# Counting the positive entries of a sparse matrix in bytes on ScalarE and VectorE instead of with TensorE, and writing out all loops, in a two-layer graph kernel

## The chip, the cores and the metric

One core of a Trainium2 chip. The metric is the device time of one execution in microseconds (us). Five engines work side by side, each with its own program: TensorE (PE; its weight loads are listed as PEld), VectorE (DVE), ScalarE (ACT), GpSimd (POOL) and SyncE (SP), which here only starts transfers. They meet through semaphores. Measured differences on this kernel under 0.2% can't be told from none.

## What is computed

`x` has 8192 rows of 256 floats, `adj` is 8192 x 8192 floats, 99.8% of them zero and the others between 0.05 and 1; all are in fp32. Cut to what matters:

```python
h = relu(layernorm(x))
x = x + relu(adj @ (max(sign(h), 0) @ sign(weight).T))         # layer 1
h = relu(layernorm(x))
head = (adj > 0) / max(sqrt(sum((adj > 0) ** 2, axis=-1)), 1e-12)
inc = adj + head                                               # layer 2
x = x + (inc @ h) / sum(inc, axis=-1)
```

The number of positive entries in a row of `adj` is needed once for each row: its inverse root is what `head` adds to each positive entry. The kernel gets that number during layer 1, when it reads `adj` the first time.

## The kernel before

**Tiling.** The host packs `adj` so that one load of 512 KB holds the transposed entries of 256 columns of `adj` for 512 of its rows: 128 partitions x (2 x 512) floats. That is a *batch*. 32 batches make a *group* (512 rows of the result, four tiles of 128), and 16 groups a layer, so each layer reads all of `adj`, 268 MB. Loads go through `adj_ring`, eight slots, issued by SP (`load_adj`, line 180) in the order of batches. SP waits for each slot: in layer 1 until `lo` of the batch eight back has been made (`lo_ready`, lines 198 and 202), in layer 2 until `inc` has.

**Stage 0** (lines 187 to 194, 240 to 245, 404 to 419, 584 to 616) makes max(sign(h), 0) @ sign(weight).T for all rows and leaves it in `feats[:, :, D:2D]`. Two further columns of `feats` hold ones, so the matmuls over `adj` give row sums too.

**Layer 1, `split1` and `batch1`.** fp32 precision comes from two parts of each float. ScalarE copies the batch into `hi` (rounded to fp32r, line 250), VectorE takes `lo = adj - hi` (line 428). TensorE takes 128 columns of `hi` at a time as weights and 258 columns of `feats` as the moving side: 8 matmuls on `hi` (line 628) and 8 on `lo` (line 640) a batch, summed over the group in four PSUM banks. `hi` and `lo` have four buffers each; ScalarE's hi of a batch waits for TensorE to have finished the batch four back (`parts_free`, line 249).

**The count.** VectorE also writes `masks = adj > 0` as bf16 ones and zeros (line 425), and in every odd batch TensorE takes the masks of two batches, 16 pieces of 128 columns, as weights against two columns of ones (line 634). That sum lands in column D+2 of the same PSUM bank. The masks lie in `inc_ring`, which layer 1 doesn't use otherwise.

**The chain of a group.** Two sets of four banks alternate, so the end of group g-1 is worked off during group g, in pieces put between batches. On VectorE: `sum_up` at batch 3 (line 440: relu of the product plus x; line 443 copies the row sums and the count out of PSUM), LayerNorm statistics at 6 and 8 (448), `take_radicands` at 10, `invert_roots` at 15, `take_degree` at 16, and `h_low` at 28 (496), once a group. On ScalarE: the square roots at batch 13 (254), relu of the normed rows at 18, 20, 22, 24 (258), the inverse roots turned into a row and stored at 23 (272), `h_high` at 26 (263) with the store of x, the store of h_lo at 30, the load of the next x at the group's end. TensorE transposes the inverse roots after batch 20 (646) and waits for `acc_free` at a group's start. In the last group of layer 1 ScalarE also loads h_lo back into `feats` in pieces of 1 MB (289).

**Layer 2, `make_inc` and `batch2`.** VectorE makes `inc = adj + (adj > 0) * inverse root` in two steps for each half batch (lines 530 and 539), ScalarE hi of it (346), GpSimd lo (232), TensorE 8 matmuls on hi and 4 on lo with 512 columns (677, 683). `finish2` divides and adds x. The first `inc` waits for `parts_free` (line 534), since its place held the masks.

**Loops.** Each engine's program is a loop over pairs of groups with the pair's batches written out. For TensorE in layer 1, lines 657 to 661: groups 0 and 1 are written out, then a loop of seven rounds.

Of the kernel before, what the change touches and what calls it, by code (L numbers as in the profile page):

```python
# [23 lines left out]
BF16 = mybir.dt.bfloat16  # L24

# [6 lines left out]
PARTS = 4  # L32
INCS = 2
# [5 lines left out]
def two_layers(nc, x, x_t, adj_p, w_t, out):  # L39
# [22 lines left out]
    with ExitStack() as ctx:  # L62
# [36 lines left out]
        masks = inc[:].rearrange("p s e -> p (s e)").bitcast(BF16).rearrange("p (s e) -> p s e", s=PARTS)  # L99
# [18 lines left out]
        mask_ready = sem("mask_ready")  # L118
# [52 lines left out]

        def landed(g, b):
            return 16 * (g * LOADS + b // SLOTS + 1)

        @block.sync
        def _(sp):
            sp.dma_start(w_raw, wt_v).then_inc(w_in, 16)

            def load_adj(g, b):
                sp.dma_start(adj[:, b % SLOTS, :], adj_p[bass.ds((g * NB + b) * P, P), :]  # L180
                             ).then_inc(adj_in[b % SLOTS], 16)

            def load_xt(c, q):
                sp.dma_start(xt_buf[q].rearrange("p (k e) -> p k e", k=KD),
                             xt_v[:, :, bass.ds(c * GW, GW)]).then_inc(xt_in[q], 16)
# [5 lines left out]
            with sp.Fori(1, G // XTS) as i:  # L191
# [5 lines left out]
            for b in range(SLOTS, NB):  # L197
                sp.wait_ge(lo_ready, b - SLOTS + 1)
                load_adj(0, b)
            with sp.Fori(1, G) as g:  # L200
                for b in range(NB):
                    sp.wait_ge(lo_ready, g * NB + b - SLOTS + 1)
                    load_adj(g, b)

            for b in range(NB):
                if b < SLOTS:
                    sp.wait_ge(lo_ready, K1 + b - SLOTS + 1)
# [3 lines left out]
            with sp.Fori(1, G) as g:  # L211
                for b in range(NB):
                    sp.wait_ge(inc_ready, JB * (g * NB + b - SLOTS + 1))
                    load_adj(g, b)

        @block.gpsimd
        def _(pool):
# [11 lines left out]
            with pool.Fori(0, K1 // PARTS) as n:  # L229
# [6 lines left out]
        def _(act):  # L236
# [3 lines left out]
            with act.Fori(0, G // 2) as i:  # L240
# [85 lines left out]
            load_x(1, 1)  # L326
            group1(0, 0, chain=False)
            group1(1, 1, first_chain=True)
            with act.Fori(1, G // 2 - 1) as i:
                for q in range(2):  # L330
                    group1(2 * i + q, q)
# [59 lines left out]
            with act.Fori(1, G // 2 - 1) as i:  # L391
# [10 lines left out]
        def _(dve):  # L402

            def make_binary(c, rounds, q):
                dve.wait_ge(xt_in[q], 16 * rounds)
                dve.wait_ge(mean_ready, c + 1)
                if not isinstance(c, int) or c >= 2:
# [8 lines left out]
            with dve.Fori(1, G // XTS) as i:  # L416
# [19 lines left out]
            def sum_up(c, q):  # L436
                dve.wait_ge(parts_free, PARTS + (c + 1) * NB)
                dve.wait_ge(x_in, 16 * (c + 1))
# [60 lines left out]
            def group1(g, q, chain=True, first_chain=False):  # L499
                c, cq = g - 1, 1 - q  # L500
                for b in range(NB):
                    split1(g, b)
                    if chain:
                        if b == 3:
                            sum_up(c, cq)
                        if b in (6, 8):
                            take_stats(c, cq, range(b - 6, b - 4))
                        if b == 10:
# [10 lines left out]
            with dve.Fori(1, G // 2) as i:  # L519
                for q in range(2):  # L520
                    group1(2 * i + q, q)

            def make_inc(g, b, q, first=False):
# [9 lines left out]
                if first and b < INCS:  # L533
                    dve.wait_ge(parts_free, PARTS + K1 - 2 + 2 * b)
# [40 lines left out]
            with dve.Fori(1, G // 2) as i:  # L575
# [5 lines left out]
        def _(pe):  # L581
# [9 lines left out]
            def products(c, q):  # L591
                pe.wait_ge(binary_ready, c + 1)
                if not isinstance(c, int) or c >= 2:
# [15 lines left out]
            with pe.Fori(1, G // XTS - 1) as i:  # L609
# [12 lines left out]
            def batch1(g, b, q):  # L622
# [24 lines left out]

            def group1(g, q, chain=True, reuse=True):
# [3 lines left out]
                for b in range(NB):  # L652
                    batch1(g, b, q)
# [5 lines left out]
            with pe.Fori(1, G // 2) as i:  # L659
                for q in range(2):  # L660
                    group1(2 * i + q, q)

# [45 lines left out]
            with pe.Fori(0, G // 2 - 1) as i:  # L708
# [25 lines left out]
```

## Time and profile before

| | us |
|---|---|
| median of three runs (lowest, highest) | 2679.02 (2677.35, 2680.66) |
| the profiled execution: its own time | 2677.25 |
| its span, first to last instruction | 2675.3 |
| TensorE's matmuls busy / weight loads busy | 2617.6 / 2306.5 |
| VectorE / ScalarE / GpSimd busy | 2319.3 / 1179.5 / 1234.0 |
| mean granted clock of TensorE, share of full | 0.991 |
| HBM read and written | 574.36 MB, 24.67 MB |

The profile is of one execution. Stage 0 takes the first 55 us, layer 1 lasts to about 1211 us, layer 2 to the end. Busy time of an engine is the union of its instructions' records; a matmul's recorded length is longer than its step from start to start, since matmuls overlap. "Idle before" is the time an engine sat idle before an instruction, and "<-" names what ended it; "issue" means that no semaphore in the profile explains it.

### The profile page before, as it was taken

To read this page: it belongs to the slowest core of one execution; us is meant where nothing else is said; L and a number is where in the kernel's file an instruction comes from. 1 tells how busy PE (TensorE), PEld (TensorE's weight loads), DVE (VectorE), ACT (ScalarE), POOL (GpSimd) and SP (SyncE) were. 2 spreads that over 40 slices of the span, in tenths; PEclk is the share of its full clock that TensorE was granted. 3 is DMA by queue.
4 is the path that set the end of the run, shared out by engine and by line. 5 is a ranking of instruction groups with operands and counts; after the bars stand their busy time and mean duration, and the time that the engine had idled before them with its cause. 6 is when DMAs were issued, how large, how long until landed. Compare 5 with 4: busy or idle time off the path is not lost.

```text
span 2675.3 us, 53550 instructions
## 1 busy us (share of the span) xinstructions
PE 2617.6 (98%) x18768; PEld 2306.5 (86%) x18768; DVE 2319.3 (87%) x3520; ACT 1179.5 (44%) x1187; POOL 1234.0 (46%) x524
## 2 busy tenths in 40 slices
PE   8999999999999999998999999999999999999999
PEld 5999999999999999996888788888887887888887
DVE  4888988898888788889988889888898898889886
ACT  3455545454545454553433334343343333433333
POOL 0000000000000000006988888888888888888886
PEclk9999999999999999999999999999999999999999
DMA  7788878787878788796666656665666666665652
GB/s 241 248 264 266 263 238 267 232 267 249 268 239 267 244 264 265 230 336 227 213 212 196 204 192 212 199 204 189 208 207 200 199 199 203 200 204 196 205 195 97
DMA packets 204266, 602.46 MB, mean 225 GB/s; under 512 B 18368, under 2 KB 66816, under 8 KB 204032
## 3 DMA queue, kind: packets, MB, share of 16 engines
q1 hardware_dynamic: 152080, 545.59, 62.1%
q10 hardware_dynamic: 51952, 53.52, 6.1%
q8 instruction: 176, 2.88, 0.4%
q14 instruction: 58, 0.48, 0.1%
HBM read 574.36 MB, written 24.67 MB: 224 GB/s over the span
## 4 chain that ended last, share of the span: by engine, by line
PE 53%; issue 46%; POOL 1%; DVE 0%; ACT 0%; POOLq 0%; DVEq 0%
PE ps L677 35%; PE ps L683 17%; POOL lo_ring L232 1%; PE ps L692 1%; DVE x_group L546 0%; ACT h_group L352 0%; DVEq L62 0%; POOLq L231 0%; POOLq L229 0%; POOL averaging L218 0%; POOL feats L220 0%; POOL norm_columns L223 0%; PE ps L646 0%; POOL identity L224 0%; POOL identity L226 0%
## 5 line engine op out<-in xcount | busy, mean ns | idle before, releaser
L232 POOL TENSOR_TENSOR lo_ring<-inc_ring,hi_ring 128x1024 fp32r<-128x1024 f32 x512 | 1232.8, 2410 | 1425.8 <-ACT hi_ring L346 1424.4
L677 PE MATMUL ps<-hi_ring,feats 128*128 128x512 f32 x4096 | 1040.4, 396 | 10.6 <-ACT hi_ring L346 5.0
L677 PEld LDWEIGHTS ps<-hi_ring,feats 128*128 128x128 f32 x4096 | 769.8, 188 | 196.5 <-issue 10.0
L346 ACT ACTIVATE hi_ring<-inc_ring 128x1024 fp32r<-128x1024 f32 x512 | 543.5, 1062 | 881.2 <-PE ps L683 567.2
L250 ACT ACTIVATE hi_ring<-adj_ring 128x1024 fp32r<-128x1024 f32 x512 | 542.5, 1061 | 544.9 <-PE ps L640 524.5
L539 DVE TENSOR_TENSOR inc_ring<-adj_ring,ps 128x512 f32<-128x512 f32 x1024 | 657.4, 683 | 104.6 <-POOL lo_ring L232 103.1
L530 DVE SCALAR_TENSOR_TENSOR ps<-adj_ring,ps 128x512 f32<-128x512 f32 x1024 | 659.1, 689 | 17.9 <-issue 15.4
L428 DVE TENSOR_TENSOR lo_ring<-adj_ring,hi_ring 128x1024 fp32r<-128x1024 f32 x512 | 624.1, 1219 | 11.4 <-ACT hi_ring L250 11.4
L628 PE MATMUL ps<-feats,hi_ring 128*128 128x258 f32 x4096 | 582.9, 285 | 33.1 <-DVE sums L443 14.8
L640 PE MATMUL ps<-feats,lo_ring 128*128 128x258 f32 x4096 | 601.1, 289 | 0.0
L628 PEld LDWEIGHTS ps<-feats,hi_ring 128*128 128x128 f32 x4096 | 533.5, 192 | 34.7 <-issue 33.6
L683 PE MATMUL ps<-lo_ring,feats 128*128 128x512 f32 x2048 | 558.1, 394 | 0.7 <-POOL lo_ring L232 0.7
L640 PEld LDWEIGHTS ps<-feats,lo_ring 128*128 128x128 f32 x4096 | 529.3, 191 | 0.2 <-DVE lo_ring L428 0.2
L425 DVE TENSOR_SCALAR inc_ring<-adj_ring 128x1024 bf16<-128x1024 f32 x512 | 353.1, 690 | 146.4 <-PE ps L640 142.8
L683 PEld LDWEIGHTS ps<-lo_ring,feats 128*128 128x128 f32 x2048 | 385.0, 188 | 90.4 <-POOL lo_ring L232 1.5
L634 PE MATMUL ps<-ones,inc_ring 128*128 128x2 bf16 x4096 | 141.6, 164 | 0.0
L634 PEld LDWEIGHTS ps<-ones,inc_ring 128*128 128x128 bf16 x4096 | 119.3, 96 | 11.6
L546 DVE SCALAR_TENSOR_TENSOR x_group<-ps,inv_degree,x_group 128x256 f32<-128x256 f32 x64 | 26.6, 478 | 36.5 <-PE ps L692 36.5
L258 ACT ACTIVATE h_group<-x_group,ln_shift,inv_root 128x256 f32<-128x256 f32 x64 | 37.5, 586 | 0.0
L243 ACT ACTIVATE feats<-ps 128x1024 f32 x16 | 16.4, 1025 | 31.0 <-PE ps L597 31.0
L409 DVE TENSOR_TENSOR h_group<-inc_ring,ps 128x1024 bf16<-128x1024 f32 x8 | 9.8, 1221 | 19.0 <-PE ps L587 19.0
L448 DVE BATCH_NORM_STATS2 bn_parts<-x_group 128x6 f32<-128x256 f32 x64 | 23.9, 415 | 0.0
(48 smaller groups left out, 264.8 us busy)
## 6 DMA issues: line engine op xcount, KB each, us to landing
adj_ring<-adj_packed SPq DMA_DIRECT2D x1024, 512.0 KB, 4.3
x_group<-x ACTq DMA_DIRECT2D x16, 512.0 KB, 8.6
x_scratch<-x_group ACTq DMA_DIRECT2D x16, 512.0 KB, 6.4
x_group<-x_scratch ACTq DMA_DIRECT2D x16, 512.0 KB, 5.0
out<-x_group ACTq DMA_DIRECT2D x16, 512.0 KB, 5.4
hlo_scratch<-h_lo ACTq DMA_DIRECT2D x15, 512.0 KB, 5.7
feats<-hlo_scratch ACTq DMA_DIRECT2D x7, 1024.0 KB, 8.4
inc_ring<-x_t SPq DMA_DIRECT2D x8, 512.0 KB, 3.9
```

Of the source, the lines that this page charges most:

```text
L232: nc.gpsimd.tensor_tensor(lo[:, s, :], inc[:, s % INCS, :], hi[:, s, :].bitcast(F32), ALU.subtract).then_inc(lo_ready, 1)
L250: nc.scalar.activation(hi[:, b % PARTS, :], adj[:, b % SLOTS, :], ACT.Copy).then_inc(hi_ready, 1)
L346: nc.scalar.activation(hi[:, b % PARTS, :], inc[:, b % INCS, :], ACT.Copy).then_inc(hi_ready, 1)
L425: nc.vector.tensor_scalar(masks[:, b % PARTS, :], adj[:, b % SLOTS, :], 0.0, None, ALU.is_gt).then_inc(mask_ready, 1)
L428: nc.vector.tensor_tensor(lo[:, b % PARTS, :], adj[:, b % SLOTS, :], hi[:, b % PARTS, :].bitcast(F32), ALU.subtract).then_inc(lo_ready, 1)
L530: nc.vector.scalar_tensor_tensor(out=u_ps[:, j, :], in0=adj[:, b % SLOTS, tiles[j]], scalar=0.0, in1=norm_ps(q), op0=ALU.is_gt, op1=ALU.mu ...
L539: nc.vector.tensor_tensor(inc[:, b % INCS, tiles[j]], adj[:, b % SLOTS, tiles[j]], u_ps[:, j, :], ALU.add).then_inc(inc_ready, 1)
L628: mm(acc1(q, t, 0, D + 2), hi[:, b % PARTS, at:at + P], feats[:, JB * b + j, D:ROW], start=b == 0 and j == 0, stop=False, skip_group_check ...
L634: mm(acc1(q, t % TILES, D + 2, D + 4), masks[:, s % PARTS, t * P:(t + 1) * P], ones[:], start=False, stop=False, skip_group_check=True)
L640: ins = mm(acc1(q, t, 0, D + 2), lo[:, b % PARTS, at:at + P], feats[:, JB * b + j, D:ROW], start=False, stop=False, skip_group_check=True)
L677: mm(acc2_t(q, f), feats[:, JB * b + j, at:at + P], hi[:, b % PARTS, j * GW:(j + 1) * GW], start=b == 0 and j == 0 and part == 0, stop=Fal ...
L683: ins = mm(acc2_t(q, f), feats[:, JB * b + j, f * P:(f + 1) * P], lo[:, b % PARTS, j * GW:(j + 1) * GW], start=False, stop=False, skip_gro ...
```

## The change

- TensorE has no mask matmuls in a batch any more. Instead masks are bytes: ScalarE writes them with Sign in 24 of a group's 32 batches (those whose number isn't a multiple of 4), right after hi; VectorE writes them with `is_gt` in 7 batches, and for batch 0 writes the mask straight into the group's counter (`begin_count`).
- Four byte masks (`MASKS`) lie in one half of `inc_ring`. VectorE adds each to a counter of bytes, two bytes at a time as 16-bit words (`count`, one batch late). At most 32 ones meet in a byte, so no byte runs over.
- Once a group VectorE adds the counter's two halves into bf16 (`fold`), and TensorE sums it over the partitions with four matmuls (`add_counts`) ahead of batch 2 of the next group, into the bank where the count stood before.
- A slot of `adj_ring` is now free when lo, ScalarE's mask and, for batch 0, the begun count are done. A sign waits for the count four batches back; `sum_up` waits for the new matmuls too (`nnz_ready`).
- `sum_up` moves from batch 3 to 5, the statistics from 6 and 8 to 7 and 9, the radicands from 10 to 11.
- ScalarE waits for all binary tiles of stage 0 before group 0.
- Every `Fori` loop on the five engines becomes a Python loop, so the programs are straight code.

The core of the diff (the other loops change in the same way):

```diff
-        masks = inc[:].rearrange("p s e -> p (s e)").bitcast(BF16).rearrange("p (s e) -> p s e", s=PARTS)
+        masks = inc[:, 0, :].bitcast(U8).rearrange("p (s e) -> p s e", s=MASKS)
+        counts = inc[:, 1, 0:GW].bitcast(U8).rearrange("p (s e) -> p s e", s=2)
+        folded = inc[:, 1, GW:GW + GW // 2].bitcast(BF16)
...
+        def masked_by_act(b):
+            return b % 4 != 0
...
+            def slot_free1(k):
+                sp.wait_ge(lo_ready, k + 1)
+                if masked_by_act(k % NB):
+                    sp.wait_ge(act_masked, act_masks(k // NB, k % NB))
+                if k % NB == 0:
+                    sp.wait_ge(counted, k + 1)
+
+            for k in range(SLOTS, K1):
+                slot_free1(k - SLOTS)
+                load_adj(k // NB, k % NB)
...
                 nc.scalar.activation(hi[:, b % PARTS, :], adj[:, b % SLOTS, :], ACT.Copy).then_inc(hi_ready, 1)
+                if masked_by_act(b):
+                    if g * NB + b >= MASKS:
+                        act.wait_ge(counted, g * NB + b + 1 - MASKS)
+                    nc.scalar.activation(masks[:, b % MASKS, :], adj[:, b % SLOTS, :], ACT.Sign
+                                         ).then_inc(act_masked, 1)
...
+            act.wait_ge(binary_ready, G)
             group1(0, 0, chain=False)
...
                 dve.wait_ge(adj_in[b % SLOTS], landed(g, b))
-                dve.wait_ge(parts_free, k + 2 - b % 2)
-                nc.vector.tensor_scalar(masks[:, b % PARTS, :], adj[:, b % SLOTS, :], 0.0, None,
-                                        ALU.is_gt).then_inc(mask_ready, 1)
+                if b and not masked_by_act(b):
+                    dve.wait_ge(counted, k + 1 - MASKS)
+                    nc.vector.tensor_scalar(masks[:, b % MASKS, :], adj[:, b % SLOTS, :], 0.0, None,
+                                            ALU.is_gt).then_inc(dve_masked, 1)
...
+            def begin_count(g):
+                if g > 1:
+                    dve.wait_ge(fold_ready, g - 1)
+                nc.vector.tensor_scalar(counts[:, g % 2, :], adj[:, 0, :], 0.0, None,
+                                        ALU.is_gt).then_inc(counted, 1)
+
+            def count(g, b):
+                k = g * NB + b
+                if masked_by_act(b):
+                    dve.wait_ge(act_masked, act_masks(g, b))
+                else:
+                    dve.wait_ge(dve_masked, dve_masks(g, b))
+                dve.wait_ge(counted, k)
+                total = counts[:, g % 2, :].bitcast(U16)
+                nc.vector.tensor_tensor(total, total, masks[:, b % MASKS, :].bitcast(U16),
+                                        ALU.add).then_inc(counted, 1)
+
+            def fold(g):
+                dve.wait_ge(counted, (g + 1) * NB)
+                if g:
+                    dve.wait_ge(nnz_ready, g)
+                nc.vector.tensor_tensor(folded, counts[:, g % 2, 0:GW], counts[:, g % 2, GW:BATCH],
+                                        ALU.add).then_inc(fold_ready, 1)
...
                     split1(g, b)
+                    if b > 1:
+                        count(g, b - 1)
+                    elif b == 0:
+                        if g:
+                            count(g - 1, NB - 1)
+                        begin_count(g)
+                        if g:
+                            fold(g - 1)
                     if chain:
-                        if b == 3:
+                        if b == 5:
                             sum_up(c, cq)
...
+            count(G - 1, NB - 1)
+            fold(G - 1)
...
-                if b % 2:
-                    pe.wait_ge(mask_ready, k + 1)
-                    for s in (b - 1, b):
-                        for t in range(JB * TILES):
-                            mm(acc1(q, t % TILES, D + 2, D + 4), masks[:, s % PARTS, t * P:(t + 1) * P],
-                               ones[:], start=False, stop=False, skip_group_check=True)
...
+            def add_counts(c, q):
+                pe.wait_ge(fold_ready, c + 1)
+                for t in range(TILES):
+                    ins = mm(acc1(q, t, D + 2, D + 4), folded[:, t * P:(t + 1) * P], ones[:],
+                             start=False, stop=False, skip_group_check=True)
+                ins.then_inc(nnz_ready, 1)
...
                 for b in range(NB):
+                    if g and b == 2:
+                        add_counts(g - 1, 1 - q)
                     batch1(g, b, q)
...
-            with pe.Fori(1, G // 2) as i:
+            for i in range(1, G // 2):
                 for q in range(2):
                     group1(2 * i + q, q)
```

## Rows read from the trace of the kernel before

**Rows 1.** The page: span and busy times of the engines.
```profile
span 2675.3 us, 53550 instructions
PE 2617.6 (98%) x18768; PEld 2306.5 (86%) x18768; DVE 2319.3 (87%) x3520; ACT 1179.5 (44%) x1187; POOL 1234.0 (46%) x524
```

**Rows 2.** Table of stretches: bounds, us, busy per engine, clock, DMA share, GB/s.
```profile
259.30:328.70 69.40, 69.40 (x771) 68.68 (x770) 62.39 (x88) 37.21 (x39) 0.00 (x0) 1.00 0.81 268
...
1132.40:1211.50 79.10, 76.92 (x851) 75.50 (x849) 66.87 (x94) 36.95 (x40) 0.00 (x0) 1.00 0.96 342
```

**Rows 3.** Waits from 300 to 1200 us: total us, times, longest; SP's queue last.
```profile
ACT hi_ring L250 <- PE ps L640: 413.1, 363, 7.8
...
PEld ps L628 <- issue: 27.4, 6, 5.2
...
SPq L180 <- DVE lo_ring L428: 690.2, 395, 10.0
```

**Rows 4.** Timeline of two batches in group 5: start, us, engine, line.
```profile
462.80 1.06 ACT L250 ACTIVATE hi_ring<-adj_ring 128x1024 fp32r<-128x1024 f32 x1 [0.41 <-PE ps L640]
463.41 1.22 DVE L428 TENSOR_TENSOR lo_ring<-adj_ring,hi_ring 128x1024 fp32r<-128x1024 f32 x1
...
464.52 1.11 PE L628 MATMUL ps<-feats,hi_ring 128*128 128x258 f32 x8
464.55 0.69 DVE L425 TENSOR_SCALAR inc_ring<-adj_ring 128x1024 bf16<-128x1024 f32 x1
464.72 1.06 ACT L250 ACTIVATE hi_ring<-adj_ring 128x1024 fp32r<-128x1024 f32 x1 [0.85 <-PE ps L640]
...
465.15 1.22 DVE L428 TENSOR_TENSOR lo_ring<-adj_ring,hi_ring 128x1024 fp32r<-128x1024 f32 x1
...
467.12 1.06 ACT L250 ACTIVATE hi_ring<-adj_ring 128x1024 fp32r<-128x1024 f32 x1 [1.34 <-PE ps L640]
```

**Rows 5.** Timeline of VectorE: instructions that come once in a group.
```profile
131.01 1.22 DVE L440 SCALAR_TENSOR_TENSOR x_group<-ps,x_group 128x1024 f32<-128x1024 f32 x1
...
399.43 1.22 DVE L496 TENSOR_TENSOR h_lo<-h_group,feats 128x1024 fp32r<-128x1024 f32 x1
...
468.87 1.22 DVE L496 TENSOR_TENSOR h_lo<-h_group,feats 128x1024 fp32r<-128x1024 f32 x1
...
1142.87 1.22 DVE L440 SCALAR_TENSOR_TENSOR x_group<-ps,x_group 128x1024 f32<-128x1024 f32 x1
```

**Rows 6.** A loop's end: TensorE's timeline, and the stretch after it.
```profile
339.49 2.08 PE L628 MATMUL ps<-feats,hi_ring 128*128 128x258 f32 x8 [3.74 <-issue]
...
339.40:342.10 2.70, 2.62 (x12) 2.62 (x13) 1.16 (x2) 0.00 (x0) 0.00 (x0) 0.50 0.81 235
```

**Rows 7.** The page's groups: busy us, mean ns of one, idle before.
```profile
L539 DVE TENSOR_TENSOR inc_ring<-adj_ring,ps 128x512 f32<-128x512 f32 x1024 | 657.4, 683 | 104.6 <-POOL lo_ring L232 103.1
...
L448 DVE BATCH_NORM_STATS2 bn_parts<-x_group 128x6 f32<-128x256 f32 x64 | 23.9, 415 | 0.0
```

**Rows 8.** Timeline of ScalarE in group 5.
```profile
447.27 1.06 ACT L250 ACTIVATE hi_ring<-adj_ring 128x1024 fp32r<-128x1024 f32 x1 [0.86 <-PE ps L640]
448.24 0.58 ACT L258 ACTIVATE h_group<-x_group,ln_shift,inv_root 128x256 f32<-128x256 f32 x1
...
456.06 0.27 ACT L272 ACTIVATE norm_turned<-ps 4x128 f32<-4x128 f32 x1 [0.95 <-PE ps L646]
...
456.95 1.06 ACT L250 ACTIVATE hi_ring<-adj_ring 128x1024 fp32r<-128x1024 f32 x1 [0.63 <-ACT norm_turned L272]
```

**Rows 9.** TensorE's waits from 1320 to 2660 us, all of them.
```profile
PE ps L677 <- issue: 2.4, 4, 0.8
```

**Rows 10.** The page's DMA issues: KB each, median us to landing.
```profile
adj_ring<-adj_packed SPq DMA_DIRECT2D x1024, 512.0 KB, 4.3
```

**Rows 11.** Line 254: duration ns min/median/max, first and last start.
```profile
L254 ACT ACTIVATE root<-radicand x16: 191/192/208, 151.5 to 1235.7; 128x8 f32<-128x8 f32 x16
L254 ACT ACT_TABLE_LOAD  x1: 1283/1283/1283, 150.2 to 150.2; - x1
```

More of the change, by code:

```diff
@@ L24 @@
 BF16 = mybir.dt.bfloat16
+U8 = mybir.dt.uint8
+U16 = mybir.dt.uint16
 P = 128
@@ L32 @@
 PARTS = 4
+MASKS = 4
 INCS = 2
@@ L117, in two_layers @@
         lo_ready = sem("lo_ready")
-        mask_ready = sem("mask_ready")
+        act_masked = sem("act_masked")
+        dve_masked = sem("dve_masked")
+        counted = sem("counted")
+        fold_ready = sem("fold_ready")
+        nnz_ready = sem("nnz_ready")
         u_ready = sem("u_ready")
@@ L170, in acc2, with act_masks, dve_masks @@
             return ps[:, 4 + 2 * q + t // 2, (t % 2) * D:(t % 2 + 1) * D]
+        def masked_by_act(b):
+            return b % 4 != 0
+        def act_masks(g, b):
+            return sum(masked_by_act(x) for x in range(NB)) * g + sum(masked_by_act(x) for x in range(b + 1))
+        def dve_masks(g, b):
+            return g * (NB - 1) + b - act_masks(g, b)
         def landed(g, b):
@@ L190, in _ @@
                 load_adj(0, b)
-            with sp.Fori(1, G // XTS) as i:
+            for i in range(1, G // XTS):
                 for q in range(XTS):
@@ L196, in _ @@
                 load_adj(0, b)
[L197 to L203, printed above, removed]
+            def slot_free1(k):
[7 more added lines that the diff above has]
+                load_adj(k // NB, k % NB)
             for b in range(NB):
                 if b < SLOTS:
-                    sp.wait_ge(lo_ready, K1 + b - SLOTS + 1)
+                    slot_free1(K1 + b - SLOTS)
                 else:
@@ L210, in _ @@
                 load_adj(0, b)
-            with sp.Fori(1, G) as g:
+            for g in range(1, G):
                 for b in range(NB):
@@ L227, in _ @@
                                     channel_multiplier=1).then_inc(consts, 1)
-            with pool.Fori(0, K1 // PARTS) as n:
+            for n in range(0, K1 // PARTS):
                 for s in range(PARTS):
@@ L238, in _ @@
             nc.scalar.activation(sgn_w[:], w_raw, ACT.Sign).then_inc(sign_ready, 1)
-            with act.Fori(0, G // 2) as i:
+            for i in range(0, G // 2):
                 for q in range(2):
@@ L326, in _ @@
             load_x(1, 1)
+            act.wait_ge(binary_ready, G)
             group1(0, 0, chain=False)
             group1(1, 1, first_chain=True)
-            with act.Fori(1, G // 2 - 1) as i:
+            for i in range(1, G // 2 - 1):
                 for q in range(2):
@@ L390, in _ @@
             group2(1, 1, second=True)
-            with act.Fori(1, G // 2 - 1) as i:
+            for i in range(1, G // 2 - 1):
                 for q in range(2):
@@ L406, in make_binary @@
                 dve.wait_ge(mean_ready, c + 1)
-                if not isinstance(c, int) or c >= 2:
+                if c >= 2:
                     dve.wait_ge(xw_ready, c - 1)
@@ L415, in _ @@
                 make_binary(q, 1, q)
-            with dve.Fori(1, G // XTS) as i:
+            for i in range(1, G // XTS):
                 for q in range(XTS):
@@ L437, in sum_up @@
                 dve.wait_ge(parts_free, PARTS + (c + 1) * NB)
+                dve.wait_ge(nnz_ready, c + 1)
                 dve.wait_ge(x_in, 16 * (c + 1))
@@ L533, in make_inc @@
                 if first and b < INCS:
-                    dve.wait_ge(parts_free, PARTS + K1 - 2 + 2 * b)
+                    if b:
+                        dve.wait_ge(nnz_ready, G)
+                    else:
+                        dve.wait_ge(counted, K1)
                 else:
@@ L574, in _ @@
             group2(1, 1)
-            with dve.Fori(1, G // 2) as i:
+            for i in range(1, G // 2):
                 for q in range(2):
@@ L592, in products @@
                 pe.wait_ge(binary_ready, c + 1)
-                if not isinstance(c, int) or c >= 2:
+                if c >= 2:
                     pe.wait_ge(xw_stored, c - 1)
@@ L608, in _ @@
                 means(1 + (q + 2) // XTS, (q + 2) % XTS)
-            with pe.Fori(1, G // XTS - 1) as i:
+            for i in range(1, G // XTS - 1):
                 for q in range(XTS):
@@ L658, in _ @@
             group1(1, 1, reuse=False)
-            with pe.Fori(1, G // 2) as i:
+            for i in range(1, G // 2):
                 for q in range(2):
                     group1(2 * i + q, q)
+            add_counts(G - 1, 1)
             def batch2(g, b, q, first=False):
@@ L707, in _ @@
             pe.wait_ge(norm_taken, G)
-            with pe.Fori(0, G // 2 - 1) as i:
+            for i in range(0, G // 2 - 1):
                 group2(2 * i + 1, 1)
```

7 lines of the change are left out of this document (3 added, 4 removed).

## The prediction

> **What bounds the kernel now.** I read the page's busy times first [rows 1]: TensorE is busy 98% of the span, VectorE 87%, ScalarE 44%. These are averages over two stages, so the next view is the table of stretches [rows 2]. In one group of layer 1 without a loop's end in it (259.3 to 328.7 us) TensorE's matmuls fill all 69.4 us, VectorE is busy 62.4 of them and ScalarE 37.2, at full granted clock. In layer 2 TensorE is full as well (shown below, where the loops come). The list of waits for 300 to 1200 us [rows 3] says the same from the other side: ScalarE waits for TensorE to give back a part buffer (413 us in 363 waits), and TensorE waits mostly for "issue", 27.4 us in six waits of up to 5.2 us.
>
> The timeline of two batches [rows 4] gives the prices. ScalarE starts hi when TensorE has finished a batch, so its starts are TensorE's clock: 1.92 us for an even batch (16 matmuls of 258 columns, 0.120 us each) and 2.40 us for an odd one. The difference, **0.48 us**, is the block of 16 mask matmuls of line 634. On VectorE the mask goes from its start to lo's in 0.60 us, and lo to the next instruction in 1.14 us: with nothing to wait for, an instruction is followed some 0.085 us before its recorded end. Two h_lo subtractions one group apart [rows 5] give the period: 468.87 - 399.43 = **69.44 us**, against 16 x (1.92 + 2.40) = 69.1 and a transpose. Fourteen groups, from the sum-up at 131.01 to the one at 1142.87, take 1011.86 us, where 14 x 69.44 is 972.2. The 39.7 us between are six loop ends. One of them is in [rows 6]: TensorE idle 3.74 us for "issue", then eight matmuls in 2.08 us instead of 1.11 [rows 4], because the granted clock stood at 0.50 from 339.4 to 342.1 us, the lower of its two levels, 1.2 GHz.
>
> **The change, step by step.**
>
> *Mask matmuls out of TensorE.* Groups 1 to 14: 14 x 16 x 0.48 = 107.5 us less. In return each group gets four matmuls with 2 columns: at 0.48 / 16 = 0.03 us each, with a little around them, 0.15 us, so 2.1 us back. A group of TensorE is then 69.44 - 7.68 + 0.15 = **61.9 us**. Whether it gets there depends on the other two engines.
>
> *VectorE.* Of its 62.4 us in a group 32 x (0.60 + 1.14) = 55.7 are masks and lo; the other 6.7 us are the LayerNorm chain. New: lo 32 x 1.14 = 36.5; 8 masks (7 and the one that begins the count) x 0.60 = 4.8; the fold of 512 bytes at most a 512-element operation, 0.683 - 0.085 = 0.60 [rows 7]; the chain 6.7; 48.6 us so far. Then 31 counts (32 with the borrowed one), each an addition of 512 two-byte words. No row has such an instruction. Upper bound: the 512-element addition of line 539, 0.60 us from issue to issue. Lower bound: a 256-element one, the statistics row with 415 ns, so 0.33 us [rows 7]. I take the lower one: the operands hold as many bytes as 256 floats do, and the mask of line 425, 1024 elements in 0.69 us against 1.22 us for lo, shows that VectorE isn't tied to one element at a time. That makes 48.6 + 32 x 0.33 = **59.2 us**, 2.7 us under TensorE's 61.9; by the upper bound it is 67.8 us. The Trainium skill has a price for it, in "VectorE: DVE Perf Modes", section "The perf-mode tier table": a two-source operation on 16-bit data in SBUF runs at twice its fp32 rate (1224 ns against 2293 ns for 2048 elements). By that the sum is the one with 59.2 us; no row of this trace shows a 16-bit two-source operation.
>
> *Bursts on VectorE.* At a group's start it now has mask, fold and two counts, at batches 5 to 11 the sum-up, statistics and radicands, at 15 and 16 the roots. A batch without extras costs 1.14 + 0.33 + 0.15 = 1.62 us against TensorE's 1.92, and the four part buffers let it run up to three batches ahead (5.8 us), so the bursts of 1 to 1.3 us are covered. The fold is done before lo of batch 1, which TensorE needs before its batch 2: add_counts waits for nothing.
>
> *ScalarE.* An activation of 1024 is followed after 0.97 us when the next is ready [rows 8]. 32 hi and 24 signs: 56 x 0.97 = 54.3. The rest of the chain is 37.2 - 32 x 1.06 = 3.3, and it waits 0.95 us for the transpose and 0.63 us around it: **59.2 us**, or 2.7 under TensorE. A sign waits for the count four batches back, which follows lo of three back: VectorE must have that anyway for TensorE's next half batch. Take: hidden. If the cover goes, ScalarE's delay reaches TensorE through hi; that is a rival below.
>
> *Loops written out.* The six loop ends between 131 and 1143 us go: 39.7 us less. Groups 0 and 1 are written out already, and TensorE has no such pause there. In layer 2 TensorE's waits for issue are 2.4 us in all [rows 9]: 2 us less. The other engines' loop ends there are under TensorE's work, worth nothing.
>
> *Group 0* loses its mask blocks too: 16 x 0.48 = 7.7 us. ScalarE's new wait for all binary tiles is over when it is reached, because its last copy of stage 0 comes after them.
>
> *Group 15* moves 342 GB/s at a DMA share of 0.96 over 79.1 us [rows 2]: the bytes of h_lo come on top. The best it can do is 4% less, 3 us; bounds 0 and 7.7 us (its mask blocks). I take 3.
>
> *Transfers elsewhere.* A group moves 268 x 69.4 = 18.6 MB; in 61.9 us that is 300 GB/s, under the 342 of group 15, where TensorE was still busy 76.9 of 79.1 us. SP spends 690 us waiting for slots [rows 3], and a load lands in 4.3 us [rows 10]; a slot is filled eight batches ahead and read four or more batches (7.7 us) later. The new conditions on a slot (sign done, and count begun for batch 0) come at most a batch after lo. Nothing for it.
>
> *The seam to layer 2.* VectorE has the last count and fold (0.9 us) ahead of the first inc, and the sum-up of group 15 waits for four matmuls behind the fold. Bounds 0 and 3 us; I take 2 more.
>
> **Sum:** 107.5 - 2.1 + 39.7 + 2 + 7.7 + 3 - 2 = 155.8 us. The profiled execution took 2677.25 us (span 2675.3), so 2521.5; the median of the three runs is 1.8 us above that execution, which gives **2523 us**.
>
> **Rivals.**
>
> *VectorE becomes the bound, counts at one word at a time* (12%). Groups 1 to 14 at 67.8 us: 1011.9 - 949.2 = 63 us less, group 0 about 5, layer 2 and the seam cancel, group 15 gives nothing: 2679 - 68 = 2611 us. For it: line 539's 512 elements take 683 ns. Against it: line 425's rate.
>
> *ScalarE becomes the bound* (12%). It has 2.7 us to spare in a group and stands in order behind roots (now two batches after the radicands instead of three), the transpose and the counts. Each of these at 1 us more makes a group 63 to 65 us: 14 times 1.1 to 3.1 us over the forecast, 2538 to 2566. A form of its own: Sign and Sqrt now alternate. The trace has one table load at the first Sqrt, 1.28 us, and none for 15 more with Copy and Relu between [rows 11]; Sign stood only ahead of that load, so no row shows whether it is in Sqrt's set. If not, two loads a group, 59.2 + 2.6 = 61.8 us, level with TensorE. "ScalarE: Activation LUTs" of the Trainium skill, section "What ACT_TABLE_LOAD costs", has 2.66 us for a switch: by that a group is 59.2 + 5.3 = 64.5 us and the time 2559 us. I give this form 3 of the 12.
>
> *The pauses stay* (4%): straight code stops somewhere else, or the fetch suffers from the fuller DMA rings. 39.7 us back: 2563 us. Against it: groups 0 and 1.
>
> *Slower* (4%): VectorE takes byte data one at a time throughout, and each count waits out the one before and the mask. Masks at 1.14 instead of 0.60 add 4.3 to the 67.8 with counts at 0.60, and losing the overlap of 0.085 us at both ends of a count adds 5.4: a group of 77.5 us, 14 x 5.2 = 73 us longer than the 72.3 it takes now with the loop ends, and about 10 in groups 0 and 15: 2762 us. It decides from a group of 72.5 us on, which is a count of (72.5 - 48.6) / 32 = 0.75 us.
>
> **How the numbers follow.** The forecast with small slips has 67%, 2508 to 2545. Added: ScalarE 12%, one word at a time 12%, pauses 4%, slower 4%, and 1% for a group of about 72 us, within 0.2%, which is what a measurement of this kernel can tell from none. The forecast's band misses some 5% at either end. Leaving out the case at 2611 as well would leave out over 2 in 10, so the range reaches it: 2505 to 2613. Faster 0.95, same 0.01, slower 0.04.
>
> **What would show it.** No matmuls of line 634 in a batch; h_lo subtractions 61 to 63 us apart; the count's row at about 415 ns (683 would be the rival); no "issue" waits of TensorE over 1 us between 60 and 1100 us; granted clock 1.00 in each group; ScalarE busy near 57 and VectorE near 59 us of a group, with TensorE still full. If TensorE waits for hi, it is ScalarE; if for lo, VectorE. I am wrong if the period is over 64 us, or if layer 2 changes by more than 5 us.

## The result and the profile after

The changed kernel takes **2516.98 us** (median of 4 runs, 2516.48 to 2520.03) against 2678.18 for the kernel before (4 runs): a ratio of 0.940, 95% interval 0.9384 to 0.9417. The forecast was 2523, of a range from 2505 to 2613. The profiled execution took 2516.7 us, its span is 2515.0.

The page of the changed kernel, with the groups that bear on the change (columns as in [rows 7]):

```profile
span 2515.0 us, 40086 instructions
PE 2483.3 (99%) x14736; PEld 2186.1 (87%) x14736; DVE 2258.6 (90%) x3648; ACT 1502.7 (60%) x1571; POOL 1234.4 (49%) x524
...
L456 DVE TENSOR_TENSOR lo_ring<-adj_ring,hi_ring 128x1024 fp32r<-128x1024 f32 x512 | 623.6, 1221 | 70.2 <-ACT hi_ring L271 68.3
...
L275 ACT ACTIVATE inc_ring<-adj_ring 128x1024 uint8<-128x1024 f32 x384 | 399.7, 1041 | 0.0
L473 DVE TENSOR_TENSOR inc_ring<-inc_ring 128x512 uint16<-128x512 uint16 x496 | 208.1, 419 | 0.1
L453 DVE TENSOR_SCALAR inc_ring<-adj_ring 128x1024 uint8<-128x1024 f32 x112 | 77.0, 688 | 0.0
```

TensorE lost 4032 matmuls (18768 to 14736). The count is recorded with 419 ns, next to the 256-element row of [rows 7] and not to the 512-element one; a byte mask takes VectorE what the bf16 mask took. The table of stretches (columns as in [rows 2]) has a group of layer 1, group 15 with the seam to layer 2, and a piece of layer 2:

```profile
550.00:611.70 61.70, 61.70 (x519) 61.65 (x519) 58.35 (x96) 57.29 (x64) 0.00 (x0) 1.00 0.89 299
...
985.00:1056.00 71.00, 65.18 (x511) 64.66 (x510) 57.59 (x96) 52.16 (x59) 0.00 (x0) 0.93 0.97 350
...
1400.00:1900.00 500.00, 500.00 (x2180) 405.55 (x2179) 448.97 (x733) 196.25 (x189) 426.64 (x179) 1.00 0.61 201
```

In a group TensorE is still full, now for 61.7 us; ScalarE went from 37.2 to 57.3 us, VectorE from 62.4 to 58.4. Group 15 is another matter: 65.2 of 71 us, at a granted clock of 0.93. VectorE's instructions that come once a group stand against [rows 5], the first and the last sum-up of the fourteen groups and two h_lo subtractions between:

```profile
126.85 1.22 DVE L493 SCALAR_TENSOR_TENSOR x_group<-ps,x_group 128x1024 f32<-128x1024 f32 x1
...
543.02 1.22 DVE L549 TENSOR_TENSOR h_lo<-h_group,feats 128x1024 fp32r<-128x1024 f32 x1
...
604.73 1.22 DVE L549 TENSOR_TENSOR h_lo<-h_group,feats 128x1024 fp32r<-128x1024 f32 x1
...
991.02 1.22 DVE L493 SCALAR_TENSOR_TENSOR x_group<-ps,x_group 128x1024 f32<-128x1024 f32 x1
```

The period is 61.71 us, and fourteen groups take 864.2 us, that is 14 x 61.7: nothing is left for pauses. The four longest entries in the list of TensorE's waits before its matmuls, over the whole execution (columns as in [rows 3]), confirm it:

```profile
PE ps L694 <- ACT hi_ring L271: 11.7, 3, 5.8
PE ps L653 <- DMA inc_ring<-x_t: 5.6, 1, 5.6
PE ps L748 <- ACT hi_ring L373: 5.0, 3, 2.1
PE ps L748 <- DVE sums L496: 1.4, 1, 1.4
```

No "issue" is in that list. The three waits for hi are the start of layer 1 (5.8 us) and two in group 15. So the 160.3 us between the two spans come from these places (the sum-up now stands two batches, 3.84 us, later in its group, which is taken out of the first and third line):

| stretch | before | after | gained | forecast |
|---|---|---|---|---|
| start to first sum-up | 131.0 | 126.85 - 3.84 | 8.0 | 7.7 |
| fourteen groups | 1011.9 | 864.2 | 147.7 | 107.5 - 2.1 + 39.7 = 145.1 |
| group 15 and seam, to the first hi of layer 2 | 68.9 | 65.3 + 3.84 | -0.2 | 3 - 2 = 1 |
| layer 2 | 1463.5 | 1458.7 | 4.8 | 2 |

### The profile page after: what moved, and what is told of

Same layout as the page of the kernel before. It is cut to its first block, busy times and chain, and to the rows that moved or that the text cites. A ratio compares the mean times of both kernels' runs of the same rounds, so it can differ in the third digit from the quotient of the medians.

```text
span 2515.0 us, 40086 instructions
## 1 busy us (share of the span) xinstructions
PE 2483.3 (99%) x14736; PEld 2186.1 (87%) x14736; DVE 2258.6 (90%) x3648; ACT 1502.7 (60%) x1571; POOL 1234.4 (49%) x524
## 4 chain that ended last, share of the span: by engine, by line
PE 95%; DMA 2%; DVE 1%; issue 1%; ACT 1%; POOL 0%; ACTq 0%; DVEq 0%; SPq 0%
PE ps L748 37%; PE ps L694 19%; PE ps L700 19%; PE ps L754 18%; DMA feats<-hlo_scratch 1%; PE ps L653 1%; PE ps L763 1%; PE ps L663 1%; DVE inc_ring L605 0%; DVE ps L593 0%; ACT hi_ring L271 0%; ACT inc_ring L275 0%; DMA inc_ring<-x_t 0%; DMA x_group<-x 0%; POOL lo_ring L253 0%
## 5 line engine op out<-in xcount | busy, mean ns | idle before, releaser
L456 DVE TENSOR_TENSOR lo_ring<-adj_ring,hi_ring 128x1024 fp32r<-128x1024 f32 x512 | 623.6, 1221 | 70.2 <-ACT hi_ring L271 68.3
L700 PE MATMUL ps<-feats,lo_ring 128*128 128x258 f32 x4096 | 577.5, 284 | 0.0
L275 ACT ACTIVATE inc_ring<-adj_ring 128x1024 uint8<-128x1024 f32 x384 | 399.7, 1041 | 0.0
L473 DVE TENSOR_TENSOR inc_ring<-inc_ring 128x512 uint16<-128x512 uint16 x496 | 208.1, 419 | 0.1
L453 DVE TENSOR_SCALAR inc_ring<-adj_ring 128x1024 uint8<-128x1024 f32 x112 | 77.0, 688 | 0.0
L264 ACT ACTIVATE feats<-ps 128x1024 fp32r<-128x1024 f32 x16 | 16.4, 1025 | 31.0 <-PE ps L663 31.0
L436 DVE TENSOR_TENSOR h_group<-inc_ring,ps 128x1024 bf16<-128x1024 f32 x8 | 9.8, 1221 | 18.9 <-PE ps L653 18.9
```

The lines of the kernel that those rows point to most:

```text
L275: nc.scalar.activation(masks[:, b % MASKS, :], adj[:, b % SLOTS, :], ACT.Sign).then_inc(act_masked, 1)
L473: nc.vector.tensor_tensor(total, total, masks[:, b % MASKS, :].bitcast(U16), ALU.add).then_inc(counted, 1)
L700: ins = mm(acc1(q, t, 0, D + 2), lo[:, b % PARTS, at:at + P], feats[:, JB * b + j, D:ROW], start=False, stop=False, skip_group_check=True)
```

## The experiments

### The two halves apart

**Only the loops written out.** Kernel before, every `Fori` turned into a Python loop; the mask matmuls stay.

```diff
-            with pe.Fori(1, G // 2) as i:
+            for i in range(1, G // 2):
```

> The kernel before with every loop written out and nothing else; the mask matmuls stay on TensorE. My theory: the two halves of the change are separate prices. The six pauses of TensorE (39.7 us between the sum-ups of the kernel before) and some 2 to 5 us of layer 2 go: 2678 - 43 = 2635 us, all groups of layer 1 about 69.4 us apart, no wait for issue over 1 us. Rival: the pauses come from something else (the fuller queue, the turn of the bank sets every two groups) and stay: 2678 us. A second rival: straight code alone is worth more than the pauses, since each engine's own loop end delays others: 2625 us or less.

Measured: 2636.3 us, ratio 0.9849 (0.9832 to 0.9865), 40 us less than before on the same chip. All fourteen groups are 69.4 us, 972.2 us in all against 1011.9, and TensorE's list of waits has no "issue". The pauses were the loop ends, and their price is the one in the prediction. In layer 2, from the first hi to the last, it takes 1441.1 us; the kernel before takes 1445.2, 4 us more.

**Only the counting changed.** The changed kernel with the loops back on four engines (SyncE straight); TensorE's in layer 1 stands for them all here.

```diff
-            for i in range(1, G // 2):
+            with pe.Fori(1, G // 2) as i:
                 for q in range(2):
                     group1(2 * i + q, q)
```

> The changed kernel with the loops of TensorE, VectorE, ScalarE and GpSimd put back (SyncE stays straight). If the two halves add up: 2517 + 43 = 2560 us, groups alternating between 61.7 and about 68 to 69 us. Rival: the halves don't add up. In the kernel before, ScalarE and VectorE were idle often enough to hide their own loop ends behind TensorE's; now they are busy 57 and 58 of 61.7 us, so their loop ends of about 5 us each push TensorE too: 14 to 16 us for each of six loop ends, 2600 us or more.

Measured: 2584.9 us, ratio 0.9664 (0.9643 to 0.9685): between the two theories. Layer 1 adds up: 901.7 us for the fourteen groups, 37.5 more than straight code. Layer 2 doesn't: 1467.1 us from first hi to last, 26.8 more than the changed kernel, where the kernel before lost 5. TensorE's waits, for 130 to 1000 us and for 1160 to 2480 us:

```profile
PE ps L695 <- issue: 25.1, 6, 4.4
...
PE ps L749 <- issue: 15.9, 6, 4.5
```

The second line stands against the 2.4 us of [rows 9]: the loop over layer 2, whose text the change doesn't touch, now pauses for up to 4.5 us at a time and not for 0.8 at most. So each half alone is worth 40 and 92 us, and both together 161; of the 29 us that the sum lacks, layer 2 is 23 (26.8 against the 4 that its loops cost in the kernel before).

**One loop of TensorE, that of layer 1.**

```diff
-            for i in range(1, G // 2):
+            with pe.Fori(1, G // 2) as i:
```

> The changed kernel with one loop back, that of TensorE in layer 1; all other programs stay straight. If the pauses of layer 1 are TensorE's own loop ends, all of them come back: 2517 + 37 = 2554 us, and layer 2 is as in the changed kernel (1455 us). Rival: the loops of ScalarE and VectorE have a part in the 37.5 us that layer 1 lost with all loops back: 2540 us or less.

Measured: 2565.1 us, ratio 0.9593 (0.9578 to 0.9607). TensorE's loop alone brings back more than all loops together: 914.3 us for the fourteen groups, 50.1 over straight code. Layer 2 takes 1440.2 us from first hi to last, as in the changed kernel. TensorE's timeline at one of the six loop ends (columns as in [rows 4]):

```profile
307.91 1.21 PE L694 MATMUL ps<-feats,hi_ring 128*128 128x258 f32 x8 [3.78 <-issue]
308.96 1.54 PE L700 MATMUL ps<-feats,lo_ring 128*128 128x258 f32 x7
312.84 0.58 PE L700 MATMUL ps<-feats,lo_ring 128*128 128x258 f32 x1 [2.34 <-issue]
313.23 1.92 PE L694 MATMUL ps<-feats,hi_ring 128*128 128x258 f32 x8
```

There are two pauses here, the second before the 16th matmul after the branch, in the middle of straight code. All six loop ends have both at these two places, 3.5 to 4.2 us and 0.7 to 2.3 us long. The matmuls behind them are slower for a while, 1.92 us for eight in place of 1.12, since the granted clock is down, near the lower of its two levels for these 3.6 us (table of stretches, columns as in [rows 2]; the last three numbers are the clock, the DMA share and GB/s):

```profile
312.80:316.40 3.60, 3.56 (x18) 3.51 (x19) 1.56 (x2) 1.06 (x1) 0.00 (x0) 0.56 0.03 6
```

**Two branches back in place of six.** TensorE's layer 1 as three rounds of four groups.

```diff
+            with pe.Fori(0, 3) as i:
+                for q in range(4):
+                    group1(4 * i + 2 + q, q % 2)
+            for g in range(14, G):
+                group1(g, g % 2)
```

> The changed kernel with TensorE's layer 1 as a loop of three rounds over four groups (groups 2 to 13) and the rest written out: two branches back instead of six. If the price is one for each branch taken, about 8 us as with six of them (50 us), this is 2517 + 16 = 2533 us. Rival: what costs is loop code as such (waits against registers, computed addresses), which slows every batch in the loop: 12 of 14 groups are in it, 2550 us or more.

Measured: 2536.0 us, ratio 0.947 (0.9456 to 0.9485). Twelve of the fourteen periods are 61.1 to 62.5 us, the one at either branch 70.1 and 70.7. TensorE's waits have two of the long pauses:

```profile
PE ps L694 <- issue: 8.4, 2, 4.3
```

So the price is for the branch taken, 8.9 us each, and code in a loop is otherwise as fast as straight code.

**All loops but TensorE's.**

```diff
-            for i in range(1, G // 2):
+            with dve.Fori(1, G // 2) as i:
```

> The changed kernel with the loops of ScalarE, VectorE and GpSimd back, TensorE and SyncE straight. One loop of TensorE alone brought back all of the pauses. So the other engines' loop ends should be worth next to nothing as long as their lead over TensorE (up to three batches, 5.8 us) covers them: 2517 to 2523 us. Rival: now that ScalarE and VectorE are busy over nine tenths of a group they can't catch up after a loop end of 5 us: 2 to 4 us for each of six ends, 2530 to 2540 us.

Measured: 2534.6 us, ratio 0.9463 (0.9448 to 0.9477). My expectation falls, the rival holds: fourteen groups take 883.8 us, 19.6 more than with straight code, 3.3 at each of six loop ends. Layer 2 takes 1440.4 us from first hi to last, as in the changed kernel: there the other engines' loops cost nothing, as forecast. The timeline at one of the loop ends of layer 1:

```profile
301.68 1.05 ACT L271 ACTIVATE hi_ring<-adj_ring 128x1024 fp32r<-128x1024 f32 x1
...
302.99 0.41 DVE L473 TENSOR_TENSOR inc_ring<-inc_ring 128x512 uint16<-128x512 uint16 x1
...
307.95 1.22 DVE L456 TENSOR_TENSOR lo_ring<-adj_ring,hi_ring 128x1024 fp32r<-128x1024 f32 x1 [4.55 <-ACT hi_ring L271]
...
309.23 1.22 PE L701 MATMUL ps<-feats,lo_ring 128*128 128x258 f32 x8 [1.53 <-DVE lo_ring L456]
309.43 0.68 DVE L462 TENSOR_SCALAR inc_ring<-adj_ring 128x1024 uint8<-128x1024 f32 x1
...
311.91 1.23 PE L701 MATMUL ps<-feats,lo_ring 128*128 128x258 f32 x8 [0.48 <-DVE lo_ring L456]
```

VectorE sits idle for 4.55 us; at the six loop ends it is 4.5 to 5.5 us. The row names ScalarE's hi, but the hi of batch 0 (the one at 301.68, which no sign follows) had ended at 302.7: the pause is VectorE's own loop end. ScalarE passes into the new group here with no gap over 0.3 us. No run has VectorE's loop alone, so the timeline alone puts all of the 19.6 us on VectorE. The pause falls where the group begins, right before batch 0 with its begin_count and fold, and its lead over TensorE is used up. In the kernel before it couldn't be told from TensorE's own pause, which came at the same place.

### Does the counting cost anything?

**No counting.** Signs, byte masks after batch 0 and additions left out of the changed kernel, with the waits for them, so its result is wrong.

```diff
-                    nc.scalar.activation(masks[:, b % MASKS, :], adj[:, b % SLOTS, :], ACT.Sign
-                                         ).then_inc(act_masked, 1)
...
-                nc.vector.tensor_tensor(total, total, masks[:, b % MASKS, :].bitcast(U16),
-                                        ALU.add).then_inc(counted, 1)
```

> The changed kernel without the signs of ScalarE, the byte masks of VectorE after batch 0 and the additions to the counter; begin_count, fold and the four matmuls of a group stay. It leaves out the counting of all batches but the first, so layer 2 adds a wrong head. My theory: the counting is wholly hidden, TensorE's matmuls are the floor: 2517 us within 3 us, groups 61.7 us. Rival: the fuller ScalarE and VectorE cost something in the last group and at the start, where hi comes late: up to 8 us less, 2509 us.

Measured: 2513.5 us, ratio 0.9391 (0.9376 to 0.9407), an interval that overlaps with the changed kernel's; the groups are 61.7 us. With 384 signs, 112 masks and 496 additions gone nothing changes in the groups: they are hidden, and TensorE's matmuls are the floor. Outside the groups they cost a little: in the profiled execution it takes 62.8 us from the last sum-up to the first hi of layer 2, in place of 65.3. TensorE's waits from 975 to 1056 us still have group 15's stall (below), 3.3 us of it in place of 5.8:

```profile
PE ps L678 <- ACT hi_ring L269: 3.3, 2, 2.4
```

**A count that takes one word at a time.**

```diff
-                nc.vector.tensor_tensor(total, total, masks[:, b % MASKS, :].bitcast(U16),
-                                        ALU.add).then_inc(counted, 1)
+                nc.vector.scalar_tensor_tensor(out=total, in0=total, scalar=1.0,
+                                               in1=masks[:, b % MASKS, :].bitcast(U16),
+                                               op0=ALU.mult, op1=ALU.add).then_inc(counted, 1)
```

> The changed kernel with the count as a scalar_tensor_tensor (times 1, plus mask) in place of tensor_tensor, on the same 16-bit words. I expect this form to take one word at a time, 0.69 us recorded and 0.60 us from issue to issue. Then VectorE needs 67 to 68 us a group and is the bound: 14 x 6.1 + some 5 us in groups 0 and 15 over 2517, 2605 us, with TensorE waiting for lo. Rival: VectorE's margin doesn't matter, since TensorE's rate or the transfers hold the group anyway: under 2530 us.

Measured: 2583.4 us, ratio 0.9654 (0.9638 to 0.967). The group of instructions, one stretch of a group, and TensorE's waits from 130 to 1000 us:

```profile
L473 DVE SCALAR_TENSOR_TENSOR inc_ring<-inc_ring 128x512 uint16<-128x512 uint16 x496 | 337.8, 681 | 0.1
```
```profile
400.00:466.30 66.30, 63.75 (x518) 62.11 (x519) 66.03 (x96) 57.66 (x63) 0.00 (x0) 1.00 0.83 279
```
```profile
PE ps L701 <- DVE lo_ring L456: 30.3, 63, 0.8
```

VectorE is full (66.0 of 66.3 us) and TensorE waits for lo: the bound moved, as the rival of the prediction had it, at 66.3 us and not 67.8, which is why it takes 2583 us and not my 2605. Same operands, same words: 681 ns against 419; an fp32 addition of 512 elements takes 683 [rows 7]. The Trainium skill ("VectorE: DVE Perf Modes", section "The perf-mode tier table") has a two-source operation on bf16 at twice its fp32 rate. The runs agree for 16-bit integers, though 683 / 419 is only 1.6, because part of an instruction's time doesn't depend on its length: from 512 to 1024 elements (lo) fp32 goes from 683 to 1221 ns, so 512 elements are 538 ns and 145 are fixed. Half of 538 and 145 is an estimate of 414 for the count, against 419 measured.

**Signs for all 31 batches.** ScalarE takes the seven masks of VectorE as well.

```diff
-            return b % 4 != 0
+            return b != 0
```

> The changed kernel with ScalarE signing all 31 batches after batch 0 (VectorE none). ScalarE then needs 57.3 + 7 x 0.95 = 64.0 us busy and about 65.5 us with its waits: it becomes the bound, groups of 65 to 66 us, 14 x 3.8 us and some 4 us more, 2573 us. Rival: ScalarE's waits in a group of the changed kernel (some 4 us) are nearly all slack that it can use, and only 64.0 - 61.7 = 2.3 us a group come out: 2550 us. A second rival: the masks' place doesn't matter because TensorE has the longest work either way: 2520 us.

Measured: 2541.8 us, ratio 0.9506 (0.9491 to 0.952), group 63.4 us: the first rival, and a little below it. The stretch of one group:

```profile
280.00:343.30 63.30, 62.57 (x518) 61.79 (x518) 54.90 (x89) 62.90 (x71) 0.00 (x0) 1.00 0.86 291
```

ScalarE is busy 62.9 of 63.3 us and is the bound. Seven signs less, at 0.95 us from issue to issue, are 56.7 us: that is what ScalarE needs in the changed kernel, 5 us under TensorE.

### Group 15 and the start

**A semaphore for each piece of h_lo**, so that ScalarE doesn't wait for one piece to land before it issues the next.

```diff
-                if m:
-                    act.wait_ge(hlo_in, 16 * m)
-                act.dma_start(feats[:, tiles, D:2 * D].bitcast(F32), hlo_v[:, tiles, :]).then_inc(hlo_in, 16)
+                act.dma_start(feats[:, tiles, D:2 * D].bitcast(F32), hlo_v[:, tiles, :]).then_inc(hlo_in[m], 16)
```

The place in the changed kernel's timeline that this aims at:

```profile
1008.37 1.04 ACT L275 ACTIVATE inc_ring<-adj_ring 128x1024 uint8<-128x1024 f32 x1
1015.21 0.37 ACTq L315 DMA_DIRECT2D feats<-hlo_scratch  x1
1015.68 2.01 ACT L271 ACTIVATE hi_ring<-adj_ring 128x1024 fp32r<-128x1024 f32 x2 [6.27 <-DMA feats<-hlo_scratch]
...
1016.79 1.67 PE L694 MATMUL ps<-feats,hi_ring 128*128 128x258 f32 x8 [1.92 <-ACT hi_ring L271]
```

> The changed kernel with a semaphore for each piece of h_lo, so ScalarE no longer waits for one piece to land before it issues the next. My theory for the stall of TensorE in group 15 (idle 1.9 and 3.9 us, and the half clock after each): it is that wait, which stands in ScalarE's order ahead of hi. Without it TensorE loses at most 2 us there: 2517 - 8 = 2509 us. Rival: the transfers themselves are the bound (share 0.97 at 349 GB/s from 980 to 1056 us), so the adj loads come late instead and hi waits for those: 2514 us or the same.

Measured: 2511.4 us, ratio 0.9391 (0.9378 to 0.9404). By the times alone that is at the edge of what can be told from 0.940; the profile tells it apart. The stretch from 985 us to the first hi of layer 2:

```profile
985.00:1049.00 64.00, 60.00 (x507) 59.81 (x505) 56.37 (x95) 51.54 (x58) 0.00 (x0) 0.99 1.04 391
```

The same 25 MB are moved in 64 us in place of 71, at 391 GB/s in place of 350. Counted from the last sum-up to the first hi of layer 2 it is 59.3 us in place of 65.3, 6.0 less. The waits for hi in group 15 are gone, and with them the stretches at the lower clock behind them (0.99 in the mean in place of 0.93); one of 5.8 us for the copied row sums stands at the seam, where it was 1.4 us in the changed kernel.

**Both starts.** As before, and group 1's x is loaded in batch 7 of group 0.

```diff
             load_x(0, 0)
-            act.wait_ge(x_in, 16)
-            load_x(1, 1)
             act.wait_ge(binary_ready, G)
...
+                    if not chain and b == 7:
+                        act.wait_ge(x_in, 16)
+                        load_x(1, 1)
```

> As the one with a semaphore for each piece of h_lo, and the load of group 1's x is issued in batch 7 of group 0, so ScalarE's first hi no longer waits for group 0's x to land (5.8 us of TensorE's idle time at 50 to 56 us of the changed kernel). Expected: 4 us less than that one, 2505 us. Rival: the first hi then waits for something else within a microsecond or two (the binary tiles, the first adj loads), and no more than 1 us comes out.

Measured: 2507.5 us, ratio 0.9374 (0.9361 to 0.9387), 3.8 us less than the one before. TensorE's wait for the first hi falls from 5.5 to 2.1 us, and the first sum-up comes 4.0 us sooner; its wait for the row sums at the seam grows from 5.8 to 7.5 us. At the seam its timeline shows ScalarE's queue held up by its own transfers:

```profile
1035.17 4.13 ACTq L313 DMA_DIRECT2D feats<-hlo_scratch  x1
...
1039.34 4.70 ACTq L349 DMA_DIRECT2D x_group<-x_scratch  x1
...
1044.13 0.60 ACT L346 ACTIVATE ps<-norm_row 128x512 f32<-128x512 f32 x1 [7.02 <-issue]
```

The issue of a piece takes 0.37 us in the changed kernel and 4.1 here, that of x1 takes 1.2 us there and 4.7 here, and the copy that VectorE needs for the first inc comes 7 us late.

**h_lo spread over the seam.** Four pieces in group 15, six batches apart; four and the load of x1 in the first group of layer 2.

```diff
-                    if last and b % 4 == 3 and b > 4:
-                        load_h_lo(b // 4 - 1)
+                    if last and b in (7, 13, 19, 25):
+                        load_h_lo((b - 7) // 6)
...
-                        if b == 3:
-                            load_h_lo(NB // 4 - 1)
+                        if b in (1, 4, 8, 11):
+                            load_h_lo({1: 4, 4: 5, 8: 6, 11: 7}[b])
```

> The kernel with both starts mended, and the pieces of h_lo spread: four in group 15 (six batches apart), four in the first group of layer 2, where the transfers have room; the load of x1 moves behind them, so ScalarE's copy of the inverse roots isn't held up by a full queue. In the kernel it starts from TensorE still waits 7.5 us at the seam and 2.1 us in group 15. Expected: 6 to 8 us less than 2507.5, 2500 us. Rival: the seam is held by the chain make_inc, sum_up, hi on VectorE and ScalarE, and only 2 to 3 us come out, 2505 us.

Measured: **2502.5 us**, ratio 0.9345 (0.9332 to 0.9358), the fastest version and clear of the changed kernel's interval. The stretch from 985 us to the first hi of layer 2:

```profile
985.00:1041.00 56.00, 55.81 (x470) 55.67 (x468) 53.06 (x91) 48.07 (x55) 0.00 (x0) 1.00 1.01 369
```

TensorE is full up to the seam, at full clock, and gets there 15 us sooner than in the changed kernel (of these, 5 are there at the first sum-up already). The issue of a piece is back at 0.4 us. From the last sum-up to the first hi of layer 2 it takes 54.4 us.

## Why the prediction was right, and where it was off

- **TensorE's group.** Forecast 61.9 us, measured 61.7, with TensorE full. The price of the mask block, 0.48 us for 16 small matmuls, holds; the 0.15 us put back for four of them was the part that was a little high.
- **The loops.** 39.7 us forecast for layer 1; the kernel with nothing but straight code shows 39.7 (1011.9 - 972.2). The rule of the Trainium skill that a taken branch out of the fetched pages breaks the instruction prefetch ("Runtime: NRT & Kernel Launch", section "Instruction fetch mechanics") fits what the runs show, and the run with two branches in place of six puts the price on the branch; no run shows the fetch itself.
- **VectorE.** The lower of the two bounds was the right one, 419 ns for the count where the row taken had 415; busy 58.4 us of a group where the sum was 59.2. The upper bound's group was set too high, 67.8 against 66.3.
- **ScalarE.** The sum of 59.2 us was too high by 2.5. It counted 1.6 us of waits as work and 0.97 us for an activation that is followed after 0.95. The step that is wrong is "2.7 under TensorE": there were 5. The 12% for ScalarE as the bound rested on it. No Sqrt brought a second table load: the trace has one of 1.28 us at the first Sqrt, at 141.7 us, and none at the 15 others, with signs between them.
- **Group 15.** This term failed in its cause. The prediction read a DMA share of 0.96 as the limit: "The best it can do is 4% less, 3 us". The transfers went at 391 GB/s as soon as ScalarE stopped waiting for each piece to land, and 6.0 us of the group's gain had been lost to that wait. In the kernel before it cost TensorE 0.9 us, in the changed kernel 5.8 us and the low clock behind it. It was the change that uncovered it, in two ways: the group is shorter, and ScalarE has less spare time. The run without counting parts them: ScalarE is as free there as before [rows 2], and TensorE still waits 3.3 us. The cost of the seam, taken at 2 us, can't be seen either: TensorE's wait for the row sums there was 2.8 us before and is 1.4 us after. That the sum of the two came out right to about 1 us (1 forecast, -0.2 measured) is luck; both terms were small.
- **Layer 2.** 4.8 us, not 2. The prediction took the list of waits [rows 9] for the price of the loop ends, and the list holds four waits, 2.4 us; between the first and the last hi the six ends cost 4.9. Straight code alone gains nearly the same there, 4 us. The prediction's own sign of being wrong stood at 5 us, so this was close.
- **The other engines' loops.** The prediction never asked what they would cost beside a faster TensorE. It put them at nothing for layer 2, and there that holds; with TensorE straight they cost 19.6 us in layer 1. So writing out "all programs" is a part of the gain and no ornament: TensorE alone would have left that much.
- **Open.** What sets the length of a pause isn't settled: 6.6 us a loop end of layer 1 in the kernel before, 6.3 with all loops on the new code, 8.4 and 8.9 with TensorE's alone; in layer 2 0.8 us in the kernel before and 4.5 with all loops on the new code. TensorE's loop of layer 2 has the same text in these last two; what differed is the text ahead of it, and the other engines' programs. Where the code lies against the pages in which it is fetched is my guess; no run shifted the same loop by itself.

## What to carry to other kernels

When an engine is full, look for its small instructions that do another engine's work: the matmuls with two columns cost only 0.03 us each, but 256 of them are 7.7 of a group's 69.4 us. Check what the relieved engine's neighbours do alone, not only their busy sums: the change took ScalarE from 54% to 93% and VectorE from 90% to 95% of a group, and waits and loop ends that had been free (a transfer awaited in ScalarE's order, VectorE's branch) began to show. Measure parts of a change one by one before you add them up: here 40 and 92 made 161.

## What the hardware showed that was not expected

- A pause after a taken branch can come in two parts, the second 16 matmuls behind the branch (3.78 and 2.34 us), and the loop of layer 2, with the same text, pauses for up to 0.8 us in one kernel and up to 4.5 us in another.
- A DMA share of 0.96 at 342 GB/s was no limit: 391 GB/s were reached in the same group, at a share of 1.04. The share isn't a scale that ends at 1.
- Two DMA issues on ScalarE's queue took 4.1 and 4.7 us instead of 0.37 and 1.2, with two pieces of 1 MB and one or two stores of 512 KB issued there and not yet landed, and all of ScalarE's work behind them waited.
- An addition on 16-bit integers takes VectorE 419 ns for 512 elements as `tensor_tensor` and 681 ns as `scalar_tensor_tensor`.
